# Splitting the first batch's key relocation at key 512 and reordering what is fetched around it

### Which function is being tuned?

```python
q, k, v = heads(layernorm(x) @ Wq + bq), heads(ctx @ Wk + bk), heads(ctx @ Wv + bv)
scores = einsum('bhqd,bhkd->bhqk', q, k) / sqrt(8)
scores = where(mask > 0, scores, -10000.0)
x = x + merge(softmax(scores) @ v) @ Wo + bo
x = x + self_attention(layernorm(x))      # 4 key/value heads, relative bias
x = x + moe(layernorm(x))                 # 8 experts, two used per token, hidden width 512
```

### What was edited?

The relocation of batch 0's first 1024 keys is split at key 512, each part released by its own high and low parts; the first fill waits for the first part only, fill 8 for the second. Batch 1's context is no longer issued by SyncE ahead of the relocation but by ScalarE, between copies that it also issues: the third role of all of batch 0's keys, in three parts. Batch 1's mask goes behind the relocation. On TensorE the second half of batch 0's values comes behind three fills. VectorE takes the low parts of batch 1's keys three units later, and GpSimd's low parts of the later queries wait for the first maxima.

```diff
 # SyncE
+            def relocate_part(part, role):
+                lo, hi = KEY_PARTS[0][part]
+                done = (reloc_first, reloc_landed[0])[part]
+                for g in range(NG):
+                    sp.dma_start(kst[0][32 * role:32 * role + 32, g, lo:hi].bitcast(F32),
+                                 (st_hi, st_lo)[role][32 * g:32 * g + 32, lo:hi].bitcast(F32)).then_inc(done, 16)
...
-            load_ctx(1)
+            sp.wait_ge(khi_ready, 1)
+            relocate_part(0, 0)
+            sp.wait_ge(klo_ready, 1)
+            relocate_part(0, 1)
             sp.wait_ge(khi_ready, 2)
-            relocate(0, 0, 0)
-            await_read(sp, ("K", 0, 0))
-            relocate(0, 0, 1)
+            relocate_part(1, 0)
+            sp.wait_ge(klo_ready, 2)
+            relocate_part(1, 1)
+            sp.wait_ge(khi_ready, 3)
+            relocate(0, 1, 0)
+            await_read(sp, ("K", 0, 1))
+            relocate(0, 1, 1)
             load_mask(1)
-            relocate_half(0, 1)
 # GpSimd
             pool.wait_ge(mark2_ready, 2)
+            pool.wait_ge(negmax_copied, 1)
             for g in range(NG):
                 query_lo(g)
 # ScalarE
             key_hi(0, 0)
+            def relocate_third(lo, hi, done):
+                for g in range(NG):
+                    act.dma_start(kst[0][64:96, g, lo:hi].bitcast(F32), st_hi[32 * g:32 * g + 32, lo:hi].bitcast(F32)).then_inc(done, 16)
+            act.wait_ge(khi_ready, 1)
+            relocate_third(0, 512, reloc_first)
             copy_ctxT(0, 1)
             act.wait_ge(khi_ready, 2)
-            for g in range(NG):
-                act.dma_start(kst[0][64:96, g, 0:1024].bitcast(F32), st_hi[32 * g:32 * g + 32, 0:1024].bitcast(F32)).then_inc(reloc_landed[0], 16)
+            relocate_third(512, 1024, reloc_landed[0])
             key_hi(0, 1)
+            act.dma_start(ctxb[:, 1, 0:2, :, :]...).then_inc(ctx_landed[1][0], 16)
+            act.dma_start(ctxb[:, 1, 2, :, :], ...).then_inc(ctx_landed[1][1], 16)
+            act.dma_start(ctail[:, 1, :], ...).then_inc(ctx_landed[1][1], 16)
+            act.wait_ge(khi_ready, 3)
+            relocate_third(1024, SK, reloc_landed[1])
             token_std(1)
 # TensorE
+                if b == 0 and f == 0:
+                    pe.wait_ge(reloc_first, RELOC)
-                if f in (0, 2 * NJ):
+                if f in (NJ if b == 0 else 0, 2 * NJ):
                     pe.wait_ge(reloc_landed[f // (2 * NJ)], RELOC * (b + 1))
...
             values(0, 0)
-            values(0, 1)
...
+            first_fills(3)
+            values(0, 1)
             first_fills(3)
             turn_context(1, 0)
...
             query(1)
-            first_fills(3)
+            first_fills(2)
             query(2)
-            first_fills(4)
+            first_fills(2)
             query(3)
 # VectorE
-                op.then_inc(read_of(use), 1)
+                    if b == 0 and half == 0:
+                        op.then_inc(klo_ready, 1)
+                if b == 0 and half == 0:
+                    dve.wait_ge(klo_ready, 2)
+                    dve.sem_inc(read_of(use), 1)
+                else:
+                    op.then_inc(read_of(use), 1)
...
             for f in range(FILLS):
                 unit(0, f)
-                if f == 7:
+                if f == 10:
                     key_lo(1, 0)
-                if f == 13:
+                if f == 16:
                     key_lo(1, 1)
```

More of the change, by code:

```diff
@@ L171, in cross_attention @@
         mask_landed = sem("mask_landed")
+        reloc_first = sem("reloc_landed_first")
         reloc_landed = [sem(f"reloc_landed{h}") for h in range(2)]
@@ L179, in cross_attention @@
         khi_ready = sem("khi_ready")
+        klo_ready = sem("klo_ready")
         unit_ready = sem("unit_ready")
@@ L434, in key_hi @@
                     act.wait_ge(reloc_landed[half], RELOC * b)
+                if b == 1 and half == 0:
+                    act.wait_ge(reloc_first, RELOC)
                 for part, (lo, hi) in enumerate(KEY_PARTS[half]):
@@ L499, in _ @@
             key_hi(0, 0)
+            def relocate_third(lo, hi, done):
[3 more added lines that the diff above has]
+            relocate_third(0, 512, reloc_first)
             copy_ctxT(0, 1)
             act.wait_ge(khi_ready, 2)
-            for g in range(NG):
-                act.dma_start(kst[0][64:96, g, 0:1024].bitcast(F32), st_hi[32 * g:32 * g + 32, 0:1024].bitcast(F32)).then_inc(reloc_landed[0], 16)
+            relocate_third(512, 1024, reloc_landed[0])
             key_hi(0, 1)
+            act.dma_start(ctxb[:, 1, 0:2, :, :].rearrange("p c j d -> p (c j) d"),
+                          io["ctx"][1][0:1024, :].rearrange("(t p) d -> p t d", p=P)).then_inc(ctx_landed[1][0], 16)
+            act.dma_start(ctxb[:, 1, 2, :, :], io["ctx"][1][1024:1536, :].rearrange("(t p) d -> p t d", p=P)).then_inc(ctx_landed[1][1], 16)
+            act.dma_start(ctail[:, 1, :], io["ctx"][1][1536:SK, :]).then_inc(ctx_landed[1][1], 16)
+            act.wait_ge(khi_ready, 3)
+            relocate_third(1024, SK, reloc_landed[1])
             token_std(1)
```

### What did one profiled run look like?

How to read it: one execution, slowest core, us unless ns; L and a number is a source line. 1 busy time by engine, 2 the same in 40 slices (tenths; PEclk the granted TensorE clock), 3 DMA queues, 4 the chain that set the end, 5 groups by cost and what they waited for, 6 DMA issues and landing times. The chain is left out here.

```text
span 698.3 us, 17197 instructions
## 1 busy us (share of the span) xinstructions
PE 644.5 (92%) x6566; PEld 503.7 (72%) x6566; DVE 404.6 (58%) x1498; ACT 409.7 (59%) x568; POOL 234.6 (34%) x209
## 2 busy tenths in 40 slices
PE   7688899999999999999999999999987888999997
PEld 4555677777767777776777767677766566889997
DVE  5486666767566676756667675676815664421212
ACT  3556676665767666666666666666574765344350
POOL 6544326243343533334352433452052140012110
PEclk9899999999999999999999999999999999999999
DMA  8944565556655555565555566435502000010111
GB/s 159 251 109 118 123 146 120 135 134 147 150 132 142 121 135 138 144 153 128 141 123 142 128 162 154 112 91 126 156 7 64 1 1 16 5 58 30 33 42 31
DMA packets 60963, 75.21 MB, mean 108 GB/s; under 512 B 9256, under 2 KB 45344, under 8 KB 60864
## 3 DMA queue, kind: packets, MB, share of 16 engines
q1 hardware_dynamic: 60528, 73.20, 44.0%
q10 hardware_dynamic: 336, 0.59, 0.3%
HBM read 33.59 MB, written 0.52 MB: 49 GB/s over the span
## 5 line engine op out<-in xcount | busy, mean ns | idle before, releaser
L858 DVE CUSTOM_DVE_ANT_0 masked_scores_junk<-scores_rows,mark_pass 128x512 bf16<-128x512 f32 (+1 forms) x512 | 267.0, 572 | 158.6 <-PE scores_rows L620 157.2
L468 ACT ACTIVATE probs<-wide 128x1024 f32<-128x1024 f32 (+1 forms) x208 | 212.3, 1023 | 147.6 <-PE wide L636 144.6
L620 PE MATMUL scores_rows<-key_stack,q_pass 96*128 96x512 f32 (+1 forms) x512 | 163.7, 407 | 9.1 <-DMA key_stack<-keys_lo 5.3
L636 PE MATMUL wide<-q_pass,key_stack 98*128 98x256 f32 (+1 forms) x832 | 140.6, 294 | 17.9 <-DVE keys_lo L845 14.4
L636 PEld LDWEIGHTS wide<-q_pass,key_stack 98*128 98x128 f32 (+1 forms) x832 | 116.2, 185 | 47.8 <-issue 42.8
L359 POOL TENSOR_SCALAR mark_pass<-mask_raw 128x1601 bf16<-128x1601 int32 x15 | 84.3, 5621 | 175.5 <-DMA mask_raw<-in_mask_BxSxS_if 151.2
L669 PE MATMUL out_acc<-probs,values 128*32 128x128 f32 (+1 forms) x3328 | 115.5, 276 | 0.9 <-issue 0.4
L350 POOL TENSOR_TENSOR q_pass<-q_roles,constants 96x256 fp32r<-96x256 f32 x128 | 75.1, 616 | 98.8 <-PE wide L636 92.6
L620 PEld LDWEIGHTS scores_rows<-key_stack,q_pass 96*128 96x128 f32 x512 | 81.2, 192 | 35.8 <-issue 17.6
L669 PEld LDWEIGHTS out_acc<-probs,values 128*32 128x32 f32 (+1 forms) x3328 | 84.1, 109 | 30.1 <-issue 25.5
L1557 ACT ACTIVATE hidden<-moe_bank,b_cols 128x512 f32<-128x512 f32 x64 | 41.2, 689 | 50.0 <-PE moe_bank L1605 48.8
(11 more groups left out here) (222 smaller groups left out, 594.8 us busy)
## 6 DMA issues: line engine op xcount, KB each, us to landing
key_stack<-keys_hi SPq DMA_DIRECT2D x124, 128.0 KB, 2.4
mask_raw<-in_mask_BxSxS_if SPq DMA_DIRECT2D x32, 400.2 KB, 6.3
key_stack<-keys_hi SPq DMA_DIRECT2D x128, 72.1 KB, 2.1
context<-in_ctx SPq DMA_DIRECT2D x16, 512.0 KB, 4.9
key_stack<-keys_lo SPq DMA_DIRECT2D x64, 128.0 KB, 2.4
key_stack<-keys_lo SPq DMA_DIRECT2D x64, 72.1 KB, 2.1
context<-in_ctx SPq DMA_DIRECT2D x16, 256.0 KB
w<-in_L_ffn_w SPq DMA_DIRECT2D x16, 256.0 KB, 3.0
```

The lines of the kernel that those rows point to most:

```text
L468: nc.scalar.activation(probs[0:r, n % 3, :], bank(use)[0:r, :], ACT.Exp).then_inc(read_of(use), 1)
L620: last = nc.tensor.matmul(s1[n % 3][:, w * i:w * i + w], q1[b % 2][0:KS, P * j:P * j + P], kst[b % 2][0:KS, j // 2, 512 * c:512 * c + w], ...
L636: last = nc.tensor.matmul(s2[0:r, 256 * g:256 * g + 256], kst[b % 2][p0:p1, g, P * t:P * t + r], q2[b % 2][p0:p1, 256 * g:256 * g + 256], ...
L858: op = nc.vector.tensor_tensor_reduce(out=sjunk[:, n % 3, at:at + w], in0=s1[n % 3][:, at:at + w], in1=a1[b % 2][:, 512 * c:512 * c + w], ...
```

### How long did it take before?

| what | value |
| --- | --- |
| time, median of 3 runs | 699.96 us (698.94 to 705.22) |
| profiled execution: own time / span | 700.24 us / 698.3 us |
| busy share of the span: PE, DVE, ACT, POOL | 92%, 58%, 59%, 34% |
| PE busy in 20-30, 30-40, 40-50, 50-60 us | 4.69, 8.13, 9.82, 7.49 us |
| DVE busy in the same stretches | 2.91, 7.49, 7.65, 5.51 us |
| DMA share in the same stretches | 1.03, 1.06, 0.36, 0.16 |
| PE busy in 90-100 us | 9.95 us |

### What did the forecast say?

With PE over 90% busy in most later stretches, savings ahead of the first attention tile shift all that follows: 1.0 to 2.2 plus 1.3, about 3 us of 700, giving 697.0 us, range 693.0 to 700.5.

### What happened to the run time?

Faster: a run takes 0.67% less time than it did.

| | before | changed |
| --- | --- | --- |
| median time | 700.41 us (19 runs) | 695.53 us (19 runs) |
| lowest and highest | 697.73 to 705.22 us | 693.96 to 700.63 us |
| ratio, 95% interval | | 0.9933 (0.9914 to 0.9951) |
| profiled span | 698.3 us | 693.9 us |

A forecast was written before the change was run, and what follows sets the result against it.

The forecast's parts named there:

- the sum: Ahead of the first maxima: 1.0 to 2.2 us plus 1.3 us, about 3 us of 700.
- ScalarE's copy of batch 1's turned context: In the prologue: stays near 31.0 us, since the values' copies and the normalization ahead of it move later too.
- The prediction's own two terms: Up to the first maxima: last unit ending 1.0 to 2.2 us earlier, and 1.3 us from deferring GpSimd's subtractions.
- the last unit: VectorE's last maximum before the first maxima are copied: ends some 1 us earlier, three units ahead roughly offsetting new gaps.
- the early landing: Key copies before the first fill: land near 21 us instead of 27.6, but first maximum only 2.2 us earlier, not 6.
- ScalarE's square root: In ScalarE's prologue stream: moves from 19.38 to about 24.5 us through eleven more issues at about 0.69 us.
- the first unit: VectorE's first maximum: starts near 26.4 us, 2.2 us earlier, after shift operations that wait for the square root.
- deferring GpSimd's subtractions: At the first maxima: takes 1.3 us off, where a small VectorE operation takes 1.44 us against neighbours' 0.2 us.
- the shift operation ahead of the first unit: On VectorE, waiting for the square root and standing before the first maximum: 1.3 us, as after 20.19 us before.
- The feared way to a slower kernel: Batch 1's context, issued near 20 us instead of 11, lands late; turning starts 4 us later, about 703 us.

### Why was the prediction right, and where it was short?

The forecast was 697.0 us, about 3 us faster, within 1%; measured were 695.53 us and a ratio of 0.9933 (0.9914 to 0.9951), 4.7 us. Direction and range held, the sum was 1.7 us short.

**The main cause.** The first half of batch 0's keys lands early enough for the first fill (TensorE's scores of one bank, of which VectorE then takes the maximum, a unit) to start at 22.73 us instead of 27.66, so nine fills instead of six are done before batch 1's keys need TensorE; and GpSimd no longer holds up VectorE at the first maxima. Together the first maxima come 3.13 us earlier. Without the split nothing is left: with the first fill made to wait for both halves, and nothing else put back, the kernel took 700.45 us, a ratio of 0.9995 (0.9976 to 1.0015) to the kernel before. That run is no price of the split by itself, since the changed order makes a late landing cost more than before (ScalarE's copy of batch 1's turned context came at 36.88 us); the split alone in the kernel before was not run. The deferral of GpSimd's subtractions, put alone into the kernel before, took 698.69 us (0.9968, 0.9947 to 0.9988).

**The account up to the first maxima** (54.71 to 51.58 us, 3.13 us), in steps from the kernel before over the one with the deferral alone to the changed one, each read from one execution:

- 0.77 us: ScalarE copies batch 1's turned context at 30.25 us instead of 31.02.
- 1.21 us: the order. With three more fills ahead of that context the maxima come 21.33 us behind the copy, against 22.54 in the kernel with the deferral alone, whose key matmuls ran equally long.
- 1.15 us: the deferral. In the kernel before the maxima came 23.69 us behind that copy, with the deferral alone 22.54 us.

The prediction's own two terms add up to the same: the last unit ends 1.92 us earlier (1.0 to 2.2 were forecast) and the small operation behind it is 1.21 us shorter (1.3). So its sum of about 3 us held up to the first maxima in these two profiles, and what it was short lies behind them.

**That the early landing would bring far less than its 5 to 6 us: right, and shown.** The prediction put the landing near 21 us (variants of the changed kernel in which the first fill waited for it show 21.01 and 21.87), ScalarE's square root at 24.5 us because of eleven more DMA issues in its stream (24.29), and said that ScalarE's copy of batch 1's turned context would stay near 31.0 us (30.25). That copy is the narrow place; the square root, the other reason that the prediction gave, by way of the first unit, is not. With the square root moved ahead of the last issues, the units began 3.35 us earlier, but the maxima moved only by the 1.51 us by which the copy moved, and stayed 21.33 us behind it; 1.24 of the 1.51 us had been won ahead of the edited place, in that execution alone. With four of ScalarE's copies issued by SyncE instead, the context copy came 2.96 us earlier, some 1.6 us of it by the edit, the maxima 3.58, and the median was 693.55 us (a ratio of 0.9920 to the kernel before, where the changed kernel has 0.9933). ScalarE had needed 2.46 us to issue those four.

**That deferring GpSimd's subtractions takes 1.3 us off: right.** The small operation ended at 53.82 us, with the two subtractions at 53.79; it now takes 0.23 us instead of 1.44, and with the deferral alone the maxima came 1.15 us sooner behind ScalarE's copy. In time the deferral alone brought 2.2 us (0.8 to 3.7).

**The terms that were mis-sized.** First, the shift operation ahead of the first unit (a small one of VectorE's, for the layer normalization) was taken over at 1.3 us, its length in the trace of before. There it had run into GpSimd's spreading of the queries (18.04 to 22.65 us); now it comes after that and takes 0.17 us. So the first unit came at 24.99 us and not 26.4, a gain of 3.6 instead of 2.2; it cost the forecast nothing, since the first unit does not set the end. Second, the last unit was put some 1 to 2 us earlier with 1 the likelier; its end moved from 51.85 to 49.93 us, 1.9 us: the three fills moved ahead were held to make up only for new gaps, and brought 1.21 us. Third, nothing was put down for the time after the first maxima, where another 0.76 us came before the second. Before:

```profile
51.00:54.00 3.00, 1.40 (x4) 0.33 (x2) 2.90 (x19) 2.19 (x3) 2.79 (x2) 1.00 0.00 0
54.00:57.00 3.00, 2.72 (x7) 0.99 (x7) 0.53 (x4) 0.45 (x1) 2.07 (x1) 0.65 0.01 3
...
54.60 3.03 PE L574 MATMUL wide<-probs,w_q_roles 128*96 128x512 f32 x4
57.39 1.16 PE L636 MATMUL wide<-q_pass,key_stack 98*128 98x256 f32 x4
```

and the changed kernel:

```profile
51.00:54.00 3.00, 2.07 (x7) 0.74 (x7) 0.44 (x3) 2.75 (x4) 1.84 (x1) 1.00 0.04 10
54.00:57.00 3.00, 2.31 (x13) 1.77 (x14) 1.64 (x5) 2.66 (x3) 3.00 (x3) 1.00 0.48 116
...
51.48 1.74 PE L605 MATMUL wide<-probs,w_q_roles 128*96 128x512 f32 x4
54.24 0.74 PE L669 MATMUL wide<-q_pass,key_stack 98*128 98x256 f32 x4 [1.03 <-DMA q_pass<-neg_max_rows]
```

The first two rows of each are busy times in stretches of 3 us (length, PE, PEld, DVE, ACT, POOL; then TensorE's granted clock as a share of 2.4 GHz, the DMA share, GB/s). In the kernel before, TensorE worked 1.40 of the 3 us while it waited for the maxima, and was then granted 0.65 on average, part of the stretch at 1.2 GHz. The last query projection took 3.03 us instead of 1.74, the first tile 1.16 instead of 0.74. The tile alone is 0.42 us; the late projection made ScalarE's copies of it late, which held the matmul behind the next tile for 0.33 us more. In the changed kernel the clock stayed at 2.4 GHz there. The other profiles go the same way: with the deferral alone the clock was 0.50 from 60 to 63 us and the second maxima came 30.50 us behind the first, against 29.84 before; in the six profiles of the changed kernel and its variants it stayed at 1.00 there, and the same stretch took 29.01 to 29.09 us. So the 0.76 us go with the clock. Why it fell in those two is not shown: with the deferral alone TensorE worked 1.62 of the 3 us ahead of the fall (57 to 60 us), but with the old order of the fills put back it worked 1.54 of 3 us as far behind the first maxima (54 to 57 us), and the clock stayed.

The times say the same of the whole kernel. The changed kernel took 700.63 us with a granted clock of 0.979, averaged over the execution, and 693.96 us with 0.993; the kernel before 704.50 us with 0.975 and 698.28 us with 0.992. Straight lines of time against clock, read at 0.990, put the deferral alone 1.2 us ahead of the kernel before, for 2.2 us measured, and the variant with the square root moved 3.3 us ahead, for 5.5 us measured (estimates from 10, 7 and 32 runs of one session). For the changed kernel (19 runs) the same working gives 3.2 us for 4.7 measured, less surely, since its runs are from another session and the kernel before differs by 1.1 us at one clock between two sessions. The mean clocks are 0.986 for the kernel before and 0.990 for the changed one. So the 1.7 us that the sum was short go for the most part with a higher clock. The kernels whose first fill started by 25.3 us in the profile have mean clocks of 0.989 to 0.992, the three others 0.986 to 0.988, which suggests that the change brings the clock with it; no run shows it.

**What else stays open.** The last 0.42 us of the profiled difference arise in the last batch, where the change edits nothing: TensorE idles 0.66 us before the tile at 499.47 us in the kernel before and 0.24 us before the same tile at 495.07 us in the changed one, both put down to "issue". The stretch between the last two maxima varied from 26.78 to 27.65 us among the eight profiles, so this part may be chance. The place of batch 1's mask was not tried alone; in neither profile did TensorE wait for the keys behind it. The landing itself varies: with the same program up to there, the first fill started at 27.66 us in one execution and at 29.37 in another. That is enough to cover the difference between 4.4 us in the spans and 4.7 to 4.9 us in the times.

**The feared way to a slower kernel** was a late landing of batch 1's context, since it is now issued near 20 us. It did not come: TensorE turned that context at 27.31 us, without a wait for it. Issued by SyncE ahead of the keys again, it delayed the first fill to 25.27 us, and the median was 696.61 us (0.9955).

### What carries over to other kernels?

An early landing is worth what the next narrow place lets through: look for the engine whose own stream stands between the landing and the end, here ScalarE with 15 DMA issues, and count those issues as its work. When a load is split, reorder the consumers so that something useful fits into the time won, and check that nothing the narrow engine needs now stands behind the split load. A small operation that takes several times as long as its neighbours is worth a look at what else runs; do not carry its length into a sum, since it may vanish or grow when it moves.

### What did the runs show of the hardware?

VectorE's shift operation on 128x7 elements took 0.17 us while GpSimd was idle, and 1.33, 1.63, 2.28 and 0.63 us when it started at 20.19, 20.09, 19.45 and 20.97 us while GpSimd spread the queries; in all four it ended 3.48 or 3.49 us after GpSimd had begun its run of eight spreads (18.04, 18.24, 18.25 and 18.11 us), as if released there. In a fifth execution it started at 21.78 us, behind that point, and took 0.37 us, to 4.06 us after the run had begun (18.09 us). The Trainium skill, "SBUF — State Buffer", section "Who interferes with whom", says that a VectorE instruction with two inputs in SBUF contends with a GpSimd instruction that reads SBUF, and its section "Summary: rules for kernel authors" that the second one to issue fully blocks until the first finishes. These lengths agree with it in that the shift operation was held, but it was held longer than one instruction: a spread takes 0.6 us, and 2.28 us reach over several.

ScalarE issued 12 copies in 2.63 + 2.50 + 2.46 us, 0.63 us each, and its next instructions waited for them ("issue", 3.95 us before the square root). The Trainium skill, "DMA: Bandwidth & Descriptors", section "Issuing engines are not separate DMA queues", says that issuing from several engines saves only the time to initiate a DMA, usually small beside the DMA itself. Here the 0.63 us of an issue are small beside the 3.6 us (median) from issue to landing of ScalarE's copies of 64 KB, but they add up on an engine that others wait for: moving four issues to SyncE brought ScalarE's square root 2.5 us forward, and its copy of batch 1's turned context some 1.6 us.
